# Weights prepared inside the first pair's stages, from packed inputs, instead of in a block ahead of the graphs

### What is the reference?

```python
# layer 1: messages over the adjacency
h = x @ W_msg;  out = relu(x @ W_upd + (adj.T @ h) / deg + bias)
# layer 2: soft slices of the nodes, a state-space mixer over 64 slices, and back
fx, xm = x @ W_fx.T + b_fx, x @ W_x.T + b_x          # 8 heads of 64
sw = softmax((xm @ W_slice.T + b_slice) / temperature)
states = (fx.T @ sw) / sw.sum();  out = hydra(states) spread by sw, @ out_w.T + out_b
# layer 3: graph attention, logits h a_12 h.T + h a_1 + h a_2, leaky relu, masked softmax, elu
# layer 4: a gated recurrence over the 256 nodes as time, U_i V_i b_i, U_c V_c b_c, U_o V_o b_o
```

### What was edited?

`prepare` is gone. The host packs the inputs, so that 16 loads replace the 44, and `adj` and `x` lie by token with long rows. `SyncE` loads pair 0's `x`, then what `gnn` needs, the adjacency, then the rest; `ScalarE` issues pair 1's `x`, slice weights, the large weights and the rest of `x`. The raw weights live in buffers of the later stages (`e_t`, `attT`, `leak`, `vals`, `fin`, `bil`). The folds, products and copies stand in the stages of pair 0, each with its own waits.

```diff
+SMALL_PARTS = {"conv": 3 * (KT + 1), "conv_b": KT + 1, "dt_bias": 2 * H, "neg_A": 2 * H, "skip_D": H, "skip": KT * 32, "norm": KT, "out_b": F}
+SLICE_PARTS = {"w_slice": G, "bias_x": KT, "a_2": 1, "temp": H}
+ROW_PARTS = {"gnn": 2 * F, "fx": DI, "slice": G, "last": F}
+
...
-        prepare(nc, t_in, w, bank, X, first_x_loaded, x_loaded, large_loaded)
-        graphs(nc, t_in, w, bank, X, x3_dram, decay_dram, first_x_loaded, x_loaded, large_loaded)
+        graphs(nc, t_in, w, bank, X, x3_dram, decay_dram)
...
+        PROD = {name: k + 1 for k, name in enumerate(("gnn", "WT", "logits", "fx", "aWT", "row_logits", "u", "att"))}
+        READY = {name: k + 1 for k, name in enumerate(("gnn", "WT", "inverse", "row_logits", "logits_raw", "aWT", "logits", "u", "att"))}
+
+        rows_raw = fin[0:1].rearrange("p a b -> p (a b)")[:, 0:sum(ROW_PARTS.values())]
+        gnn_loads = [(w["consts"][:], t_in["consts"]), (raw_gnn, t_in["gnn_raw"]), (rows_raw, t_in["rows_raw"])]
+        slice_loads = [(slice_raw, t_in["slice_raw"]), (raw_x.rearrange("p k f -> p (k f)"), t_in["x_raw"]),
+                       (late, t_in["late_raw"]), (raw_fx, t_in["fx_raw"])]
+        loads = [(w["small"][:], t_in["small"]), (leak[:].rearrange("p a b -> p (a b)")[:, 0:6 * F], t_in["uv_raw"]), (row_u, t_in["u_row"])]
+        GNN_LOADED, SLICE_LOADED, LOADED = 16 * len(gnn_loads), 16 * len(slice_loads), 16 * len(loads)
+
...
+                    if isinstance(i, int) and i == 0:
+                        for dst, src in slice_loads[2:]:
+                            sp.dma_start(dst, src).then_inc(slice_loaded, 16)
+                        for dst, src in loads:
+                            sp.dma_start(dst, src).then_inc(weights_loaded, 16)
+                        sp.wait_ge(cleared, CLEARED)
+                        sp.dma_start(decay_lines, dec[0:2 * NP, :]).then_inc(decay_cleared, 16)
 
...
-                sp.wait_ge(cleared, CLEARED)
-                sp.dma_start(decay_lines, dec[0:2 * NP, :]).then_inc(decay_cleared, 16)
+                sp.dma_start(X[:, 0:TP * F], t_in["x"][:, 0:TP * F]).then_inc(first_x_loaded, 16)
+                for dst, src in gnn_loads:
+                    sp.dma_start(dst, src).then_inc(gnn_weights_loaded, 16)
...
                     if isinstance(i, int) and i == 1:
-                        dve.wait_ge(x_loaded, 16 * (X_LOADS - 1))
+                        dve.wait_ge(second_x_loaded, 16)
+                    if isinstance(i, int) and i == 2:
+                        dve.wait_ge(x_loaded, 16 * X_LOADS)
                     layer_stats("gnn", i)
 
                 def gnn_norm(i):
+                    if isinstance(i, int) and i == 0:
+                        dve.wait_ge(prod, PROD["gnn"])
+                        V.tensor_copy(w["gnn"][:], bank[2][:, 0:2 * F]).then_inc(ready, 1)
                     layer_rows("gnn", i, "rowsT")
+                    if isinstance(i, int) and i == 0:
+                        scale_weights()
+
+                def scale_weights():
+                    dve.wait_ge(slice_loaded, SLICE_LOADED)
+                    V.tensor_scalar(clamped_temp, temp, 1e-6, None, ALU.max).then_inc(clamped, 1)
+                    dve.wait_ge(weights_loaded, LOADED)
+                    V.tensor_scalar(w["conv"], w["conv"], 0.5, None, ALU.mult)
+                    V.tensor_scalar(w["conv_b"], w["conv_b"], 0.5, None, ALU.mult)
+                    V.tensor_scalar(w["norm"], w["norm"], 0.5, None, ALU.mult)
+                    for h in range(H):
+                        V.tensor_copy(w["states"][:, h, P:P + 1], w["ident"][:, 127:128])
+                    dve.wait_ge(prod, PROD["WT"])
+                    V.tensor_copy(WT, bank[2][:, 2 * F:3 * F]).then_inc(ready, 1)
+                    dve.wait_ge(clamped, 1)
+                    V.reciprocal(temp, clamped_temp).then_inc(ready, 1)
+
+                def make_logits():
+                    inv = broadcast(temp, 2, G)
+                    dve.wait_ge(prod, PROD["logits"])
+                    dve.wait_ge(ready, READY["inverse"])
+                    halves = row_logits.rearrange("p (k e g) -> p e k g", e=2, g=G)
+                    for e in range(2):
+                        products = bank[1 + 3 * e][0:1, :].rearrange("p (k e g) -> p e k g", e=2, g=G)[:, e]
+                        last = V.tensor_tensor(halves[:, e], products, broadcast(b_slice, 1, KT), ALU.add)
+                    last.then_inc(ready, 1)
+                    for e in range(2):
+                        parts = [ap.rearrange("p (k e g) -> p e k g", e=2, g=G)[:, e] for ap in (raw_logits, bank[6 + e][:, :])]
+                        V.tensor_tensor(parts[0], parts[1], inv.rearrange("p (k e) g -> p e k g", e=2)[:, e], ALU.mult)
+                    dve.wait_ge(ready, READY["row_logits"])
+                    V.tensor_tensor(row_logits.rearrange("p (h g) -> p h g", g=G), row_logits.rearrange("p (h g) -> p h g", g=G), inv[0:1],
+                                    ALU.mult).then_inc(ready, 1)
+                    dve.wait_ge(prod, PROD["aWT"])
+                    V.tensor_copy(w["states"][:, :, 0:P], bank[3][:, :].rearrange("p (h c) -> p h c", c=P))
+                    V.tensor_copy(aWT[:, 0:F - 1], bank[2][:, 3 * F:4 * F - 1])
+                    V.tensor_copy(aWT[:, F - 1:F], a_2).then_inc(ready, 1)
 
...
                 def slc_norm(i):
+                    if isinstance(i, int) and i == 0:
+                        make_logits()
                     layer_rows("slc", i, "pooled1")
+                    if isinstance(i, int) and i == 0:
+                        dve.wait_ge(prod, PROD["row_logits"])
+                        V.tensor_copy(w["logits"][:], bank[5][:, :]).then_inc(ready, 1)
 
...
+                    if isinstance(i, int) and i == 0:
+                        dve.wait_ge(prod, PROD["u"])
+                        V.tensor_copy(w["u"][:], bank[4][:, 0:3 * F]).then_inc(ready, 1)
+                        dve.wait_ge(prod, PROD["att"])
+                        V.tensor_copy(w["att"][:], bank[7][:, 0:2 * F])
+                        V.tensor_copy(w["bilinear"][:], bank[7][:, 2 * F:3 * F]).then_inc(ready, 1)
...
+                act.dma_start(X[:, TP * F:2 * TP * F], t_in["x"][:, TP * F:2 * TP * F]).then_inc(second_x_loaded, 16)
+                for dst, src in slice_loads[:2]:
+                    act.dma_start(dst, src).then_inc(slice_loaded, 16)
+                for name in ("in", "out", "fin"):
+                    act.dma_start(w[name][:].rearrange("p k n -> p (k n)"), t_in[f"w_{name}"]).then_inc(large_loaded, 16)
+                act.dma_start(X[:, 2 * TP * F:], t_in["x"][:, 2 * TP * F:]).then_inc(x_loaded, 16)
...
+                def split_v():
+                    pool.wait_ge(weights_loaded, LOADED)
+                    Q.tensor_scalar(w["v_near"][:], raw_v, F16_MAX, -F16_MAX, ALU.min, ALU.max).then_inc(split, 1)
+                    pool.wait_ge(split, 1)
+                    for part in range(3):
+                        Q.tensor_copy(w["v"][:, part, :], raw_v).then_inc(split, 1)
+                        if part < 2:
+                            pool.wait_ge(split, 2 * part + 2)
+                            Q.tensor_tensor(raw_v, raw_v, w["v"][:, part, :], ALU.subtract).then_inc(split, 1)
...
+                        if n == TP - 1 and isinstance(i, int) and i == 0:
+                            split_v()
...
+                def fold(dst, raw, bias=None):
+                    last = T.matmul(dst, w["fold"], raw, start=True, stop=bias is None)
+                    if bias is not None:
+                        last = T.matmul(dst, last_row, bias, start=False, stop=True)
+                    return last
+
+                def multiply_weights():
+                    pe.wait_ge(slice_loaded, SLICE_LOADED)
+                    pe.wait_ge(ready, READY["gnn"])
+                    T.matmul(bank[2][:, 2 * F:3 * F], raw_W, w["fold"], start=True, stop=True).then_inc(prod, 1)
+                    for h in range(H):
+                        half = slice(64 * (h % 2), 64 * (h % 2) + 64)
+                        T.matmul(bank[6 + h % 2][:, h * G:(h + 1) * G], raw_x[half, h // 2, :], w_slice[half, :], start=True, stop=True)
+                    for h in range(H):
+                        half = slice(64 * (h % 2), 64 * (h % 2) + 64)
+                        last = T.matmul(bank[1 + 3 * (h % 2)][0:1, h * G:(h + 1) * G], bias_x[half, h // 2:h // 2 + 1], w_slice[half, :],
+                                        start=True, stop=True)
+                    last.then_inc(prod, 1)
+
+                def fold_logits():
+                    fold(bank[3][:, :], raw_fx, row_fx).then_inc(prod, 1)
+                    pe.wait_ge(ready, READY["WT"])
+                    T.matmul(bank[2][:, 3 * F:4 * F], a_12T, WT, start=True, stop=True).then_inc(prod, 1)
+                    pe.wait_ge(ready, READY["logits_raw"])
+                    fold(bank[5][:, :], raw_logits, row_logits).then_inc(prod, 1)
+
```

(191 more changed lines are left out.)

20 lines of the change are left out of this document (3 added, 17 removed).

### Where does the old version spend its time?

How to read it: one execution, slowest core, us unless ns; L and a number is a source line. 1 busy time by engine, 2 the same in 40 slices (tenths; PEclk the granted TensorE clock), 3 DMA queues, 4 the chain that set the end, 5 groups by cost and what they waited for, 6 DMA issues and landing times. The chain is left out here.

```text
span 1255.2 us, 34047 instructions
## 1 busy us (share of the span) xinstructions
PE 1083.8 (86%) x10209; PEld 826.3 (66%) x10209; DVE 901.0 (72%) x3723; ACT 552.6 (44%) x1915; POOL 341.1 (27%) x348
## 2 busy tenths in 40 slices
PE   5489999999999999999999897478888887887885
PEld 2368788888878888887888685345555555555553
DVE  1376998898888889888987963366666666666665
ACT  0144555555455556545554542233333333333333
POOL 1125433443444344344433422000000000000000
PEclk9999999999999999999999998699999999999998
DMA  8301120111112021201200110000000000000000
GB/s 254 126 2 34 35 61 26 49 45 54 30 34 59 25 58 35 59 25 34 59 25 18 43 44 26 17 19 22 17 21 19 19 20 17 21 17 21 19 19 14
DMA packets 55882, 48.43 MB, mean 39 GB/s; under 512 B 6391, under 2 KB 50683, under 8 KB 55836
## 3 DMA queue, kind: packets, MB, share of 16 engines
q1 hardware_dynamic: 49940, 39.65, 11.2%
q10 hardware_dynamic: 5896, 8.20, 2.1%
HBM read 39.18 MB, written 8.65 MB: 38 GB/s over the span
## 5 line engine op out<-in xcount | busy, mean ns | idle before, releaser
L1872 PEld LDWEIGHTS bank<-h_parts,v_rec 128*128 128x128 bf16 x2304 | 75.0, 96 | 178.1 <-DVE h_parts L1747 177.9
L1872 PE MATMUL bank<-h_parts,v_rec 128*128 128x32 f16 x2304 | 100.1, 178 | 89.7 <-DVE h_parts L1747 89.7
L1856 PE MATMUL bank<-v_rec 128*128 128x384 bf16 x759 | 165.5, 327 | 0.0
L1435 PE MATMUL bank<-statesT,w_in 128*128 128x128 f32 x1152 | 148.1, 278 | 0.7 <-ACT statesT L1053 0.7
L1435 PEld LDWEIGHTS bank<-statesT,w_in 128*128 128x128 f32 x1152 | 139.1, 192 | 11.7 <-issue 9.5
L1819 POOL TENSOR_TENSOR rstd<-var,root 128x1 f32<-128x1 f32 x64 | 34.6, 540 | 397.8 <-DVE var L1714 397.8
L1792 ACT ACTIVATE factor<-bank 128x32 f32<-128x32 f32 x256 | 50.9, 199 | 203.5 <-PE bank L1877 203.5
L1741 DVE TENSOR_TENSOR_SCAN cell<-factor,addend 128x64 f32<-128x64 f32 x256 | 74.6, 291 | 74.6 <-ACT addend L1794 62.2
L1268 POOL TENSOR_TENSOR shares<-expo,ssum 128x512 f32<-128x512 f32 x64 | 79.5, 1244 | 150.3 <-DVE ssum L767 150.3
L1747 DVE TENSOR_TENSOR h_parts<-o_gate,tanh_c 128x32 f16<-128x32 f32 x256 | 49.3, 192 | 76.0 <-ACT tanh_c L1798 76.0
L1848 PE MATMUL bank<-rowsT,u_rec 128*128 128x128 f32 x384 | 91.2, 321 | 0.4 <-ACT rowsT L1786 0.4
(11 more groups left out here) (235 smaller groups left out, 2517.8 us busy)
## 6 DMA issues: line engine op xcount, KB each, us to landing
dec<-decay_scratch SPq DMA_DIRECT2D x32, 261.0 KB, 4.1
adj_a<-in_adj SPq DMA_DIRECT2D x16, 512.0 KB, 4.7
adj_t<-in_adj SPq DMA_DIRECT2D x16, 512.0 KB, 3.7
x_scratch<-X SPq DMA_DIRECT2D x32, 128.0 KB, 1.8
x_in<-x_scratch SPq DMA_DIRECT2D x64, 64.0 KB, 1.8
out<-x_out SPq DMA_DIRECT2D x64, 64.0 KB
w_in<-in_in_wT ACTq DMA_DIRECT2D x1, 2336.0 KB, 13.9
w_out<-in_hy_out_wT ACTq DMA_DIRECT2D x1, 1024.0 KB, 11.9
```

The source lines that it names most:

```text
L1435: last = T.matmul(psum[:, (j % KT) * 128:(j % KT + 1) * 128], w["in"][:, k, j * 128:(j + 1) * 128], statesT[:, k, :], start=(k == 0), stop ...
L1856: T.matmul(bank[6][:, C:4 * C], w["v"][:, 0, 0:F], w["v"][:, n, :], start=True, stop=True)
L1872: T.matmul(gates[q % 2][g][:, k * B:(k + 1) * B], w["v"][:, share, g * F:(g + 1) * F], h_parts[:, 0, :], start=False, stop=True, skip_grou ...
```

### How fast was the old version?

| what | value |
|---|---|
| median of 3 runs | 1258.08 us |
| profiled execution, its own time | 1256.95 us |
| its span | 1255.2 us |
| TensorE, VectorE, ScalarE, GpSimd busy | 86%, 72%, 44%, 27% |
| first load of X (256 KB), issue to landing | 5.0 us |
| first adjacency load (512 KB), issue to landing | 4.1 us |
| granted clock, mean | 0.983 |
| four transposes on TensorE (L1348) at 58.76 us | 1.09 us |
| four transposes on TensorE (L1348) at 86.23 us | 0.63 us |

### Did it help?

Run time went down by 1.1%.

The kernel takes 1244.88 us (median of 4 runs, 1243.37 to 1245.59) against 1257.78 us, a ratio of 0.9889 with a 95% interval of 0.9877 to 0.9902. The profiled execution took 1243.37 us, its span is 1241.6 us against 1255.2 us.

The account below looks back on a forecast made before the run. The weights' block held up the start; afterwards VectorE is close to full (18.83 of 20 us), so the start's gain should last. 26 us gained less 10 to 12 given back leaves 14 to 16: 1243 us, range 1235 to 1250 us.

Parts of the forecast that it names:

- The start: Pair 0's normed rows, at the kernel's start: they begin at about 12 us instead of 38.1, a gain of 26 us.
- The products ahead of the first messages: TensorE in pair 0's first layer: 3.6 us of products, some 0.7 hidden behind ScalarE's copy, so 2.9 us given back.
- The logits: Fold of the logits, behind VectorE's scaling and ahead of the transposes: two pieces of 2.07 us, about 4 us given back.
- The recurrence's fold and the attention's products: In pair 0's stages: two fold pieces of 1.65 us, with attention's products and VectorE's copies, cost 3 to 5 us.
- The sum: Over pair 0's start and stages: 26 us gained, 10 to 12 us given back, 14 to 16 us left.
- What follows: After pair 0's fill: steady stages and recurrence stay as they are, so the start's gain should reach the end whole.
- The way to the slower side: In the fill, new waits thin TensorE's work, delaying its speed rise a pair: some 25 us, 1268 us; slower, chance 0.04.

### Why was the prediction right, and which of its terms were not?

The forecast was 1243 us (1235 to 1250 us); the kernel took 1244.88 us against 1257.78 us. The main cause of the gain is that pair 0 no longer stands behind the whole of the weights' preparation: its first statistics start at 4.45 us instead of 34.33 us. Two pairs of kernels show what the place of the work is worth. With the same packed loads but all folds and products back in front of pair 0's rows, the kernel took 1261.5 us, 0.2% more than before the change, and so gained nothing. With the large loads issued later as well, it took 1248.15 us with the work in front and 1238.17 us with the work in the stages (1259.15 us before the change, beside them): the place is worth 10 us there, and the packed loads, in that order, another 11 us. In the change's own order, with the work in front, the packed loads bring nothing. Half of the 30 us is then given back in pair 0's stages. A lead, below, is how much earlier than before the change pair 0 starts a stage.

- The start. The forecast put the gain at pair 0's rows at 26 us, from one load's 5.0 us and an estimate of 12 us for the first fold. It was 27.9 us: the load had landed by 4.45 us, the rows began at 9.10 us. Right, a little small.
- The products ahead of the first messages: 2.9 us forecast, 2.5 us measured (a lead of 25.8 us at layer 1's hidden matmuls, 23.3 us at its messages). Right.
- The loads. The forecast had no term for waiting on a load after the first; this is the step that failed. Two waits cost 5.6 us: 2.1 us for the adjacency, which landed at 14.1 us (the lead falls from 27.9 to 25.8 us), and 3.5 us for the last small load, which VectorE awaits until 28.56 us, ahead of the degree stage that follows the messages (23.3 to 19.8 us). Both were late because 7.2 MB of large weights and `x`, issued by ScalarE in the first 4 us and needed only after 60 us, moved at the same time. With these loads alone issued later, the adjacency was cast at 8.53 us, the degree stage came 7.2 us earlier, and the kernel took 1238.2 us, a ratio of 0.9834 to the kernel before instead of 0.9889. With only the scaling that awaits the last small load moved a stage later, the degree stage came 3.2 us earlier, and the kernel took 1238.6 us (0.9833).
  The Trainium skill, "DMA: Bandwidth & Descriptors", section "Rules for kernel authors", says that spreading loads over issuing engines gives no more bandwidth, as all run on the same 16 DMA engines and interleave. The two traces agree: the first adjacency load, issued at 2.5 us in both on SyncE's queue, was there after 11.6 us beside ScalarE's large loads and after 6.0 us without them.
- The logits. The forecast took the fold's two pieces, 4 us, as the cost; the lead fell by 5.3 us (19.8 to 14.5 us). VectorE's scaling, from 38.03 to 40.04 us, comes first and had no price, then the fold from 40.09 to 44.16 us; only copies and rows hide behind it. An under-sized term.
- The recurrence's fold and the attention's products: 3 to 5 us forecast, none measured on TensorE. They delayed the first pooling, but the second, which before waited 1.61 us for GpSimd's shares (74.78 us), now follows the first without a gap (eight matmuls in 3.60 us at 58.70 us), and the layer's states start on TensorE with the lead unchanged at 14.5 us. The fold's two pieces also ran at the higher of TensorE's two clocks, in 0.81 and 0.91 us instead of the 1.65 us that the forecast took. The copies of these weights on VectorE cost 0.9 us (14.5 to 13.6 us). An over-sized term.
- The sum. It held by luck: the loads (5.6 us) and the logits (1.3 us) cost more than forecast, while the start (1.9 us), the products (0.4 us) and the recurrence's and attention's work (2.1 to 4.1 us) came out better, so that 13.6 us of lead were left where 14 to 16 us were forecast.
- What follows. The steady stages were to stay as they are, and do: one adjacency load to the next takes 43.72 us before (222.63 to 266.35 us) and 43.74 us after (209.90 to 253.64 us). The recurrence begins 13.5 us earlier and the span is 13.6 us shorter.
- The way to the slower side, a rise of TensorE's speed that comes a whole pair later, did not come about. The lasting rise moved with the pipeline: before the change four transposes at 64.10 us still took 1.06 us and the hidden matmuls at 66.40 us were the first quick ones (1.03 us, 2.08 us at 41.60 us); after it four transposes took 0.60 us at 49.40 us.

Part of TensorE's speed was still lost in two stretches. The new waits did thin its work: the granted clock had risen to the higher level of 2.4 GHz at 25.36 us, but fell to the lower one of 1.2 GHz at 28.77 us, while TensorE stood idle from 25.75 to 30.86 us behind VectorE, and the logits' fold ran at the lower level. With the large loads issued later it rose at 26.99 us and fell at 30.40 us just so, in an idle time from 28.80 to 32.99 us. A pair of matmuls like the fold's second piece took 1.12 us at 27.26 us there, in the short time at the higher level, against 2.07 us at 42.09 us in the change; by an estimate from these two the lower level costs the logits' two pieces about 2 us, which no run tried to win back. Later TensorE waits 2.27 us for the scaled states, its granted clock is at 0.50, the lower level, from 68 to 71 us, and eight matmuls with `w_in` take 2.05 us where the kernel before needs 1.13 us. The first layer's rows of pair 2 start with a lead of 11.3 us (73.94 against 85.28 us); at the recurrence it is 13.5 us again. Where these 2 us come back was not followed.

### What carries over to other kernels?

Work that prepares weights need not end before the data starts: give each product to the stage ahead of its first use, and the first tile starts when its own load lands. The moved work isn't free on the path of the first tile, so write down for each piece whether the engine that takes it on was waiting there; a fold that fell into a wait cost nothing here, one in a chain between two engines cost its whole length. Then issue by first use: loads that nobody needed soon, issued on the other queue, held back the ones that the first tile was waiting for, and one wait for "all small loads" made the earliest user wait for the last.

### What did the runs show of the hardware that was not expected?

The granted clock that the profile's windows show isn't enough to tell TensorE's rate at the start. In the kernel after they show 1.00 until 28 us and 0.50 from 30 to 45 us, yet the four hidden matmuls of a stage take 2.05 us already at 15.84 us, and 1.11 us only at 50.69 us. The trace's record of the clock begins with the clock's first change, at 25.36 us there and at 66.14 us in the kernel before, and the windows count full speed where it holds nothing. So a pair of 512-wide folds takes 2.08 us at 27.30 us in the kernel before, where the windows show 1.00, and 2.07 us at 40.09 us in the kernel after, where they show 0.50. The Trainium skill, "TensorE: Matmul & The Clock Gate", section "What's actually happening", says that the throttled state is the default; the durations of the start agree with it. From its first change on, the record fits the durations: the eight message matmuls that span 25.36 us take 1.85 us, where the kernel before took 2.09 us, and four transposes take 0.60 us at 49.40 us, right behind the rise at 49.25 us, instead of 1.09 us at 10.35 us. Ahead of the first change, durations of equal instructions are the only reading.
